# Issuing the feed-forward weight staging ahead of the attention input stage, and one reordered step in the attention loop

## The edit

The staging loops are issued right after the loads of Wg, Wv and Wo, on the same GpSimd queue, and their first load waits for nothing in place of the last eviction of stage A. The buffer `wstg` moves from the group of buffers that lives through stage B to the group that is closed at the end of stage A. Separately, in the loop of stage B, `emit_em` for step i-19 is issued before `emit_e` and `emit_srq` for step i-17. No arithmetic changes.

```diff
@@ buffers
-    wstg = sbb("wstg", [128, 2048], BF16)
     g_sb = sbb("g_sb", [128, NC * GP], BF16)
...
     xpair = [sba2(f"xpair{i}", [128, 2 * D], F32) for i in range(2)]
+    wstg = sba2("wstg", [128, 2048], BF16)
@@ after the loads of Wg, Wv, Wo
+    stg_free = None
+    for j in range(16):
+        lds = []
+        for s in range(2):
+            f = 2 * j + s
+            lds.append(b.dma("G", f"wstg{s}",
+                             wstg[:, 1024 * s:1024 * s + 1024].rearrange(
+                                 "p (k f) -> p k f", k=8),
+                             wfcT[:, 128 * f:128 * f + 128].rearrange(
+                                 "(k p) f -> p k f", p=128),
+                             waits=[stg_free]))
+        wr = b.dma("G", "wcw", wfcC[:, 2048 * j:2048 * (j + 1)], wstg[:],
+                   waits=lds)
+        stg_free = wr
+    for q in range(16):
...
+        stg_free = wr
+    tok_wcache = stg_free
@@ end of stage A
-    stg_free = (tok_g, tok_v)
-    for j in range(16):
...
-    tok_wcache = stg_free
@@ loop of stage B
+        if i >= 19 and i - 19 < NSTEP:
+            emit_em(*hq(i - 19))
         if i >= 17 and i - 17 < NSTEP:
             emit_e(*hq(i - 17))
             if (i - 17) % NT % 2 == 1:
                 emit_srq(hq(i - 17)[0], hq(i - 17)[1] - 1)
-        if i >= 19 and i - 19 < NSTEP:
-            emit_em(*hq(i - 19))
```

More of the change, by code:

```diff
@@ L201, in build_core @@
     tok_wo = wload(woT_sb, woT, NC, "wo")
+    stg_free = None
[13 more added lines that the diff above has]
+    for q in range(16):
+        ld = b.dma("G", "wstg", wstg[:].rearrange("p (j d) -> p j d", j=2),
+                   wprojT[256 * q:256 * (q + 1), :].rearrange(
+                       "(j p) d -> p j d", p=128),
+                   waits=[stg_free])
+        wr = b.dma("G", "wcw", wprojC[:, 2048 * q:2048 * (q + 1)], wstg[:],
+                   waits=[ld])
+        stg_free = wr
+    tok_wcache = stg_free
     g3 = g_sb[:].rearrange("p (c t) -> p c t", c=NC)
```

## The computation

```python
# x: (8, 2048, 1024); 16 heads of 64; window of 128
x = x + attn(layernorm(x))
x = x + ffn(layernorm(x))

# attn
g = heads(x @ Wg.T + bg);  v = heads(x @ Wv.T + bv)
corr = (g @ g.T) / (|g_i| * |g_j| + 1e-8)
corr = (corr * m + 1) / 2                      # m: j <= i and j >= i - 128
denom = mean(corr, over j) + 0.5
fit = 1 / (denom * sum(1 / denom, over i))
out = softmax(corr * fit * m + (1 - m) * -1e10) @ v
return out @ Wo.T + bo

# ffn
h = relu(x @ W_fc.T) ** 2                      # 1024 -> 4096
y = h @ W_proj.T                               # 4096 -> 1024
mem = 0; 5 times:
    mem = 0.9 * mem + y - (mem > 1)
    spikes += (mem > 1)
return spikes / 5
```

## Where the time went without the edit

| | before |
|---|---|
| time, 2 runs | 1959.8 and 2007.0 us (median 1983.4) |
| the profiled execution's own time | 1955.15 us |
| its span on the slowest core | 1954.1 us (all cores 1940.1 to 1954.1) |
| TensorE busy | 52% of the span |
| VectorE, ScalarE, GpSimd busy | 35%, 34%, 7% |
| chain that ended last | PE 34%, DMA 31%, DVE 12%, ACT 11%, issue 11% |
| HBM | 147.15 MB read, 33.55 MB written |

### Profiler output for the unedited kernel

How to read it: one execution, slowest core, us unless ns; L and a number is a source line. 1 busy time by engine, 2 the same in 40 slices (tenths; PEclk the granted TensorE clock), 3 DMA queues, 4 the chain that set the end, 5 groups by cost and what they waited for, 6 DMA issues and landing times.

```text
span 1954.1 us, 16534 instructions; the slowest of 8 cores (1940.1 to 1954.1 us)
## 1 busy us (share of the span) xinstructions
PE 1025.4 (52%) x4632; PEld 433.6 (22%) x4632; DVE 689.2 (35%) x1639; ACT 667.4 (34%) x1467; POOL 129.5 (7%) x216
## 2 busy tenths in 40 slices
PE   0145557700000046666666657878787886787810
PEld 0022223300000012222222223333333332333300
DVE  1202221000000045556555532020970395069078
ACT  1453333200000036666666655531541254044000
POOL 0000000022211100000000000101100110111100
PEclk9997778955555555555555558989999998999965
DMA  9730000165655510000000013344535444445401
GB/s 191 192 97 0 0 1 0 22 97 97 104 110 112 113 33 1 1 1 1 1 1 1 1 55 118 120 140 129 151 110 171 129 138 164 120 138 156 147 31 54
DMA packets 78909, 158.71 MB, mean 81 GB/s; under 512 B 38627, under 2 KB 38884, under 8 KB 78820
## 3 DMA queue, kind: packets, MB, share of 16 engines
q0 software_dynamic: 63824, 106.97, 22.8%
q1 hardware_dynamic: 14996, 50.68, 7.9%
HBM read 147.15 MB, written 33.55 MB: 92 GB/s over the span
## 4 chain that ended last, share of the span: by engine, by line
PE 34%; DMA 31%; DVE 12%; ACT 11%; issue 11%; POOL 1%; DVEq 0%; SPq 0%; ACTq 0%; POOLq 0%
PE psY L796 8%; PE psY L834 7%; DMA wfcb<-wfcC 7%; DMA wpb<-wprojC 6%; DMA wstg<-wfcT 4%; DMA wstg<-wprojT 4%; PE psG L293 4%; ACT ebf L526 4%; ACT PT L585 3%; DMA xpair<-xin 3%; PE psV L359 3%; DMA wfcC<-wstg 3%; PE psPV L599 2%; DMA wprojC<-wstg 2%; PE psPT L577 2%
## 5 line engine op out<-in xcount | busy, mean ns | idle before, releaser
L796 PE MATMUL psY<-x2nT,wfcb 128*128 128x512 bf16 x1024 | 241.6, 394 | 51.3 <-DMA wfcb<-wfcC 50.4
L478 PE MATMUL psD<-g_sb 64*128 64x256 bf16 x256 | 99.2, 389 | 322.4 <-DMA wprojC<-wstg 318.6
L834 PE MATMUL psY<-wpb,h_sb 128*128 128x512 bf16 x1024 | 232.6, 384 | 43.6 <-DMA wpb<-wprojC 42.7
L599 PE MATMUL psPV<-PT,v_sb 128*64 128x128 bf16 x512 | 104.2, 308 | 98.6 <-ACT PT L585 98.6
L526 ACT ACTIVATE ebf<-C,fit 128x256 f32<-128x256 f32 x256 | 151.6, 592 | 2.3 <-DVE em L565 0.6
L796 PEld LDWEIGHTS psY<-x2nT,wfcb 128*128 128x128 bf16 x1024 | 100.0, 101 | 192.2 <-issue 90.5
L484 DVE SCALAR_TENSOR_TENSOR C<-psD,mask_sb 128x256 f32<-128x256 f32 x16 | 6.7, 418 | 376.6 <-PE psD L478 376.6
L834 PEld LDWEIGHTS psY<-wpb,h_sb 128*128 128x128 bf16 x1024 | 98.3, 99 | 176.6 <-issue 69.4
L577 PE MATMUL psPT<-ident_sb,em 128*128 128x128 bf16 x512 | 98.1, 295 | 56.2 <-DVE em L565 56.2
L805 ACT ACTIVATE frb<-psY 128x512 f32<-128x512 f32 x128 | 76.7, 599 | 121.0 <-PE psY L796 120.8
L506 ACT ACT_TABLE_LOAD x1 | 1.3, 1283 | 328.1 <-PE psS L503 328.1
(11 more groups left out here) (99 smaller groups left out, 1307.1 us busy)
## 6 DMA issues: line engine op xcount, KB each, us to landing
wfcb<-wfcC POOLq DMA_DIRECT2D x64, 512.0 KB, 4.3
wpb<-wprojC POOLq DMA_DIRECT2D x64, 512.0 KB, 4.1
xa<-xin SPq DMA_DIRECT2D x32, 512.0 KB, 4.6
xpair<-xin SPq DMA_DIRECT2D x8, 1024.0 KB, 12.7
wstg<-wfcT POOLq DMA_DIRECT2D x32, 256.0 KB, 4.8
wfcC<-wstg POOLq DMA_DIRECT2D x16, 512.0 KB, 3.3
wstg<-wprojT POOLq DMA_DIRECT2D x16, 512.0 KB, 5.1
wprojC<-wstg POOLq DMA_DIRECT2D x16, 512.0 KB, 2.9
```

The costliest lines, as they stand in the source:

```text
L478: md = b.op("T", lambda h, hc=hc, hp=hp, qt=qt, qb=qb: h.matmul(psD[qb][:], g_sb[hp:hp + 64, GP * hc + 128 + 128 * qt:GP * hc + 256 + 128 ...
L599: mpv = b.op("T", lambda h, h_i=h_i, hp=hp, qt=qt, q4=q4, pb=pb, half=half: h.matmul(psPV[pb][hp:hp + 64, 128 * (q4 % 2):128 * (q4 % 2) + ...
L796: mmt = b.op("T", lambda h, f=f, fp=fp, k=k, gi=gi: h.matmul(psY[f % 2][:], wfcb[fp % 2][:, 1024 * (f % 2) + 128 * k:1024 * (f % 2) + 128 ...
L834: last = b.op("T", lambda h, f=f, f2=f2, tti=tti, nh=nh, pj=pj: h.matmul(psY[pj][:], h_sb[:, 512 * f + 128 * tti:512 * f + 128 * tti + 128 ...
```

## Timing with the edit

Faster: a run takes 14.9% less time than it did.

| | before | after |
|---|---|---|
| median time | 1965.3 us (10 runs) | 1664.8 us (11 runs, 1659.5 to 1681.8) |
| ratio | | 0.8506, 95% interval 0.8473 to 0.8539: faster by 15% |
| profiled execution, slowest core | 1954.1 us | 1672.4 us |
| TensorE, VectorE, ScalarE busy | 52%, 35%, 34% | 62%, 42%, 40% |
| start of stage A's last matmul / of stage B's first (core 3) | 377.6 / 696.6 us | 389.6 / 413.2 us |

Core 3 is compared in both traces (spans 1954.1 and 1652.6 us), because in the profiled execution after the change cores 4 to 7 were granted a lower mean clock (0.75 to 0.76 against 0.78). Stage B took the same to 0.5 us on cores 0 to 3 of each trace.

What follows compares the result with a forecast made beforehand. The prediction took the staging between stages A and B as a latency-bound serial chain, 317 us and wholly exposed. Its sum was 1957 - 300 (border) - 8 (stage B) = 1649 us; it predicted 1650 us, range 1615 to 1690.

Steps and rivals of the forecast that it cites:

- The main mechanism: Between stages A and B: the staging, 32 serial rounds taking 317 us, is wholly exposed; started early, it runs beside stage A.
- The border's term: Between stages A and B: with the staging started behind Wo's load, stage B starts near 396 us, 300 us less.
- I allow 10 us: Beside stage A: allowance for the staging sharing DMA engines with the x loads from 80 to 120 us, 10 us.
- bound by latency: Staging chain between stages A and B: 32 serial load-and-write rounds of 9.9 us each, limited by latency.
- The new order: Stage B: em ahead of the wait for the exponential takes that wait out of em's path, 8 us less.
- what stays: Stage B: ScalarE's wait for psPV (27.4 us), a loop of PT, psPV and eviction through in-order queues, remains.
- The clock: Stage B: granted clock 0.50, the 1.2 GHz level, expected again with TensorE still idle some 18 us at the border.
- The way to no gain: Staging beside stage A: contention makes rounds about 20 us, chain ends at 708 us, kernel about 1965 us; slower 0.01.

## Afterwards

### Why the prediction was right, and where a term was off

It forecast 1650 us in a range of 1615 to 1690; measured were 1664.8. The main mechanism was right. One term was 21 us too large and one 5 us too small, so the errors partly cancel: with the measured sizes its sum is 1957 - 279 - 13 = 1665 us.

**The main cause.** The weight staging was a chain of 32 load-and-write rounds in which no compute engine worked, between stage A's end and the first matmul of stage B, and that matmul waited 318.6 us for its last write. Issued early, it runs beside stage A, and that wait is 23.3 us. The cause was isolated in both directions: with only the staging early the kernel took 1679.2 us against 1958.9, and with the staging left late but not waited for at the border 1640.4 us.

**The border's term, right in mechanism and 21 us too large.** The prediction said: chain start at 68 us, its 317 us, 10 us for contention, stage B at 396 us, 300 us less. By the medians of cores 0 to 3 stage B started at 414.5 us, 279 us less. The step that was mis-sized is "I allow 10 us" for contention. On core 3 the load of Wo, issued at 4.0 us, landed 61.6 us later, at 65.6 us; 65.6 + 317 = 383, and stage B started at 413.2, so the chain ended 30 us late. About 25 us of this passed beside the x loads of stage A: 9 us in the first load (from Wo's landing to the first write 15.1 us, where the first round's load took 6.5 before), and 16 us in the first four rounds (58.6 us in place of 4 x 10.65). The other 6 us came later, in rounds with no x loads beside them, and their cause is open. The row that spoke of contention was there: a DMA share of 0.57 from 80 to 120 us, and rounds whose own share was 0.57. The sum is above 1, so both could be expected to lose pace there. The prediction called the chain bound by latency, but beside the x loads GpSimd's wait for a round's load rose from 4.8 to 5.0 us to 8.0 to 10.1 us, so a good part of a round was not fixed.

**The border stays a wait for the staging.** The prediction expected the chain to end after stage A, at 396 against 378 us, and it did, at 413 against 391. Stage A also ended later, by 12 us on core 3 and by 10 to 26 us over the eight cores, but this was hidden behind the chain. With the wait for the staging taken out of the border, the changed kernel took 1644.2 us.

**The new order: 13 us, forecast 8.** Stage B fell from 463.8 to 451.2 us on core 3, and with the new order alone to 450.8. The prediction took the loop of the transpose's eviction (PT), the product with v (psPV) and its eviction as what stays, and it did: a pair of steps inside a head takes 3.17 or 3.45 us, before and after. The gain is at the borders between the 16 heads, which the prediction did not name. There em (the normalized and masked weights, made on VectorE) stood in VectorE's queue behind a sum that waits for the old head's last exponential, itself held behind the new head's statistics on ScalarE. The 15 borders became 10.9 us shorter in sum. Here the prediction also misread a row: it took the window's 369 us for stage B's length, which is 463.8 us, since the window ended at 1065 us and the stage at 1160. That did not enter the sum.

**The clock: the level as forecast, its ground not.** Stage B ran at a granted clock of 0.50, the 1.2 GHz level, in every run, with an idle border of 319, 28, 23 or under 2 us before it. The prediction expected this because TensorE would still be idle at the border. In the changed kernel the level does fall there: the clock was 1.00 up to 390 us, when TensorE went idle, and 0.50 from 394 us. But with the border's wait gone it fell all the same, within some 4 us of stage B's start (0.91 from 392 to 396 us, 0.50 after; the first matmuls of the correlation took 266 ns, the median one 391 ns). So the idle gap is not what holds stage B at the lower level. It stays there through stage B's own work, in which TensorE is busy for 60% of the time (278.8 of 463.8 us). What in that work decides it was not tried; the busy share alone does not, as the mean granted clock in stage A was 0.79 from 160 to 240 us, where TensorE was busy for 55%. The Trainium skill, "TensorE: Matmul & The Clock Gate", section "What's actually happening", says that the gate follows how busy TensorE has been recently. The traces agree: the level fell both when TensorE went idle at the border and, with no pause, when its busy share fell from 100% in 340 to 380 us to 57% in 392 to 396 us.

**The way to no gain.** The prediction's case for it needed staging rounds of about 20 us throughout. The longest were 15.4 us, and rounds over 13 us came only while the x loads ran.

### What to carry to other kernels

When no compute engine is busy in a stretch, look at what the first instruction behind it waits for, and ask whether it needs that: here a border that counted every semaphore held the attention stage for weights that only the last stage reads. Moving the work earlier brought 280 us; not waiting for it brought about 318 us without moving anything, because the chain then ran beside a stage that uses no DMA. Before work is moved beside another stage, add the DMA shares of the two stretches. Here 0.57 and 0.57 come to more than 1, and rounds of 10.7 us became rounds of 15 us, while the x loads took 66.6 us in place of 53.9. One case is no rule, but such a sum is a reason to allow for both to grow.

### What the runs showed of the hardware

A chain of casting loads (f32 to bf16, 1 MB read a round) and write-backs on GpSimd's queue ran beside the attention stage at almost no cost: 464.5 against 463.8 us, although GpSimd issued 80 transfers while VectorE was busy for 266 us. The same chain beside the 512 KB x loads stretched from 10.7 to 15.4 us a round. And TensorE, busy for 60% of the time in stage B, was granted the 1.2 GHz level there for 450 us on end in all six kernels, although in two of them it came from 2.4 GHz with under 2 us of pause.
